# The stages ahead of the attention heads put in another order, in a kernel for a macaron block on eight cores

## The chip, the cores and the metric

The kernel runs on one Trainium2 chip, on all eight of its cores; cores 0 to 3 are one die and 4 to 7 the other. Each core runs the same program on its own share of the data and they do not exchange anything. The metric is the device time of the slowest core in microseconds, as the median of several runs. The engines of a core are TensorE (PE; its weight loads are PEld), VectorE (DVE), ScalarE (ACT), GpSimd (POOL) and SyncE (SP), which here issues all the DMAs.

## The reference, cut to what matters

Two batches of 1024 tokens with 128 features go through half a feed-forward block, attention with 16 heads of 64, and the other half:

```python
def ffn(x, W_r, W_k, W_v, mu_r, mu_k):
    x_prev = shift_by_one_token(x)                  # zeros ahead of the first
    xr = mu_r * x + (1 - mu_r) * x_prev
    xk = mu_k * x + (1 - mu_k) * x_prev
    return sigmoid(xr @ W_r.T) * (square(relu(xk @ W_k.T)) @ W_v.T)

def attention(x, wq, bq, wk, bk, wv, bv, wo, bo):   # H, DK, DV = 16, 64, 64
    q, k = rope(heads(x @ wq.T + bq), heads(x @ wk.T + bk))
    v = heads(x @ wv.T + bv)
    attn = softmax(causal(q @ k.T) / sqrt(DK))
    return merge(attn @ v) @ wo.T + bo

x = x + 0.5 * ffn(layernorm(x), ...)
x = x + attention(layernorm(x), ...)
return x + 0.5 * ffn(layernorm(x), ...)
```

All inputs and the output are float32.

## The kernel before, in words

**Shares.** A batch belongs to four cores. Each core computes the first feed-forward block and the keys for all 1024 tokens of its batch (blocks of 128 rows, plus a ninth, small tile of halo rows), but queries, attention outputs and the last feed-forward block only for its own quarter: 8 pieces of 33 tokens, 264 columns.

**Engine programs.** Each engine has an instruction list written out by hand, and the engines meet at semaphores alone. What stands earlier in an engine's list runs earlier. There is no planner.

**The first feed-forward block** works in three groups: the halo tile (group 0), tiles 0 to 3 (group 1) and tiles 4 to 7 (group 2). VectorE takes the statistics (L587, L590), GpSimd makes the scales (L381, L384), VectorE normalizes (L595), TensorE transposes (L811), ScalarE copies the operands (L469, L470), one of them shifted by a token. TensorE projects keys (L822, L823) and gates (L831, L832); ScalarE applies relu (L487) and sigmoid (L492), VectorE squares (L625), TensorE makes the values (L840). `update_residual` on VectorE scales values by gates (L634, written to XN), adds to X (L637) and takes the statistics of the attention's normalization, whose scales are made on GpSimd and which is applied by VectorE into XN again (L595). Ahead of the first block's products VectorE mixes the weights with mu (L612, L616), and behind that fills the first 32 rows of all key slots of KB with ones (L620).

**Weights.** ScalarE rounds the query and key weights in four steps (L482), when the weights and the biases have landed; GpSimd makes the rests, four subtractions (L409). GpSimd also zeroes the first 32 rows of QB (L391), sets two columns of VO, and prepares the value weights: a copy of a column, a subtraction over all heads and a copy of the biases (L399, L401, L405). TensorE multiplies value and output weights head by head, four groups of four heads (L862), right after the first block; ScalarE copies each group out of PSUM (L504) into VO. Groups use two banks in turn, so the third waits for ScalarE's first copy.

**Into attention.** TensorE transposes the normalized tokens (L811), ScalarE and VectorE split them into a head and a rest (L509, L510, L655, L657). Then come the first six units: for each of the first two quads of heads the queries (264 columns), the keys of the first and of the second half (512 columns). A unit is two fills of a PSUM bank by three matmuls each (L892), in three banks in turn, so that a fill waits for VectorE's products of the third last. VectorE multiplies with the rotation tables (L675), GpSimd adds (L434), ScalarE rounds (L527), GpSimd subtracts (L438). For the unit (0, 2) VectorE does GpSimd's part itself (L686, L690, `rotate_quickly`). SyncE then stacks keys and queries into KS, KB, QS, QB.

**Heads.** Scores are made with KS and QS (L906) and a mask (L916); a running maximum of them (L536, L704) is transposed (L943), reduced (L709), turned to rows (L949) and written into rows of QB (L721). A second matmul adds the rests and, through the rows of ones in KB, the negative maximum (L927). ScalarE takes exponentials (L545), TensorE weighs the tokens (L964) and projects with VO (L978), VectorE adds the output (L736). The four units of each later quad lie between the heads.

**Lines touched:** SyncE's list of loads, GpSimd's list from L391 to L418, ScalarE's waits at L480 and the copies at L504, VectorE's L607 to L637, the waits in `products`, `shift_rows`, and on TensorE `project_keys`, the place of L862, and the waits ahead of the first scores.

Of the kernel before, what the change touches and what calls it, by code (L numbers as in the profile page):

```python
# [14 lines left out]
ALU = mybir.AluOpType  # L15
ACT = mybir.ActivationFunctionType
F32 = mybir.dt.float32
# [47 lines left out]
AUX = 32  # L65
# [42 lines left out]
def macaron(nc, x_in, halo_in, w_in, b_in, wv_in, wo_in, bv_in, bo_in, rope_k_in, rope_q_in, wr_t, wk_t, wv_t, mu_in,  # L108
            mask_in, tiles_in, first_in, out):
    ctx = ExitStack()  # L110
    with ctx:
# [45 lines left out]
        KB = sb("KB", [AUX + DK, K_RING, S], F32R)  # L157
        QS = sb("QS", [P, Q_RING, NQ], F32R)
        QB = sb("QB", [AUX + DK, Q_RING, NQ], F32R)
# [5 lines left out]
        wvo = parts_k[0:DK, 1, :, :].rearrange("p a n -> p (a n)").rearrange("p (a h e) -> p a h e", a=2, h=H)  # L165
        bv = sb("bv", [DK, H])
# [21 lines left out]
        tables_loaded = sem("tables_loaded")  # L188
        constants_set = sem("constants_set")
        identity_ready = sem("identity_ready")  # L190
# [101 lines left out]
        def _(sp):  # L292
# [8 lines left out]
            sp.dma_start(b_all[:, :, :], b_in).then_inc(weights_loaded, 16)  # L301
            for n, source in enumerate((wv_in, wo_in)):
                sp.dma_start(wvo[:, n, :, :], source).then_inc(value_weights_loaded, 16)
            sp.dma_start(bv[:, :], bv_in).then_inc(value_weights_loaded, 16)
            sp.dma_start(rope_q[:, :, :], rope_q_in).then_inc(tables_loaded, 16)
            sp.dma_start(rope_k[:, :, :], rope_k_in).then_inc(tables_loaded, 16)
# [3 lines left out]
            sp.dma_start(bo[:, :], bo_in).then_inc(mask_loaded, 16)  # L310

            def stack_queries(g):

                sp.wait_ge(part_rests_ready, 2 * pool_units(g, UNIT_Q))
                for h in range(QUAD):
                    rows = slice(HALF * h, HALF * (h + 1))
                    sp.dma_start(q_dram[g, h].rearrange("a p n -> p a n"),
                                 parts_q[rows, :, :]).then_inc(q_stored, 16)
                sp.wait_ge(q_stored, 16 * QUAD * (g + 1))
                if g >= 2:  # L320

# [6 lines left out]
                sp.dma_start(QB[AUX:AUX + DK, slots, :].bitcast(F32), rests).then_inc(q_loaded[g % 2], 16)  # L328

            def stack_keys(h):  # L330
# [16 lines left out]
                for a in range(2):  # L347
                    sp.dma_start(KB[AUX + HALF * a:AUX + HALF * (a + 1), slot, :].bitcast(F32),
                                 parts_k[rows, g % 2, a, :]).then_inc(kb_loaded[slot], 16)
# [20 lines left out]
        def _(pool):  # L370
            pool.memset(ident[:, :], 0.0).then_inc(constants_set, 1)
            pool.memset(neg_half[:, :], -0.5).then_inc(constants_set, 1)
            pool.memset(eps[:, :], EPS).then_inc(constants_set, 1)
            pool.wait_ge(constants_set, 3)
# [12 lines left out]
            for g in range(3):  # L387
# [3 lines left out]
            pool.memset(QB[0:AUX, :, :].bitcast(F32), 0.0).then_inc(aux_set, 1)  # L391
# [3 lines left out]

            pool.wait_ge(value_weights_loaded, 48)
            pool.tensor_copy(wv_first[:, :], wvo[:, 0, :, 0]).then_inc(value_weights_ready, 1)  # L399
            pool.wait_ge(value_weights_ready, 1)  # L400
            pool.tensor_tensor(wvo[:, 0, :, :], wvo[:, 0, :, :],  # L401
                               wv_first[:, :].unsqueeze(2).to_broadcast([DK, H, E]),
                               ALU.subtract).then_inc(value_weights_ready, 1)
            pool.wait_ge(value_weights_ready, 2)
            pool.tensor_copy(wvo[:, 0, :, 0], bv[:, :]).then_inc(value_weights_ready, 1)  # L405
# [6 lines left out]
            weight_rests(0)  # L412
            norm_scale(1, 0, GROUP_TILES[0], rows_of(1, GROUP_TILES[0][0]))
            norm_scale(1, 1, GROUP_TILES[1], rows_of(1, GROUP_TILES[1][0]))
            weight_rests(1)
            weight_rests(2)
            norm_scale(1, 2, GROUP_TILES[2], rows_of(1, GROUP_TILES[2][0]))
            weight_rests(3)  # L418
# [40 lines left out]
        def _(act):  # L459
            def operands(g):  # L460
# [7 lines left out]
                else:  # L468
                    act.activation(XT[:, GROUP_COLS[g]], PS[:, g, :], ACT.Copy)  # L469
# [10 lines left out]
            act.wait_ge(weights_loaded, 32)  # L480
# [21 lines left out]
            for g in range(QUADS):  # L502
                act.wait_ge(vo_summed, g + 1)
                act.activation(VO[:, QUAD * g:QUAD * (g + 1), 0:E],  # L504
                               PS[:, 4 + g % 2, :].rearrange("p (h e) -> p h e", e=E), ACT.Copy).then_inc(vo_ready, 1)
# [48 lines left out]
            for unit in FIRST_UNITS[:-2]:  # L554
                round_unit(*unit)
# [28 lines left out]
        def _(dve):  # L584
# [22 lines left out]
            normalize(0, 2, *group(0, 2), X, XN)  # L607


# [4 lines left out]
            for n, place in enumerate((FFN_K, FFN_R)):  # L614
                dve.wait_ge(weights_mixed, n + 1)
                dve.tensor_tensor(ffn_w[:, place + 1, :], ffn_w[:, place + 1, :], ffn_w[:, place, :],  # L616
                                  ALU.subtract).then_inc(weights_mixed, 1)


            dve.memset(KB[0:AUX, :, :].bitcast(F32), 1.0).then_inc(keys_ones_set, 1)  # L620

# [6 lines left out]
            def update_residual(g):  # L628
# [5 lines left out]
                dve.scalar_tensor_tensor(out=XN[rows, places, :], in0=values, scalar=0.5, in1=XN[rows, places, :],  # L634
                                         op0=ALU.mult, op1=ALU.mult).then_inc(halves_ready, 1)
                dve.wait_ge(halves_ready, g + 1)
                dve.tensor_tensor(X[rows, places, :], X[rows, places, :], XN[rows, places, :],  # L637
# [22 lines left out]
            def products(g, u, half):  # L660

                n, cols = unit_no(g, u), slice(0, unit_cols(u))
                fill = 2 * n + half
                if n >= 2 and half == 0:

                    before = divmod(n - 2, UNITS)
                    if before == QUICK_UNIT:
                        dve.wait_ge(quick_rests_ready, 2)
                    else:
                        dve.wait_ge(part_rests_ready, 2 * pool_units(*before))  # L670
# [42 lines left out]
            def shift_rows(h):  # L713

                slot = h % Q_RING
                if h == 0:
                    dve.wait_ge(aux_set, 2)
# [3 lines left out]
                dve.tensor_tensor(QB[0:QTILES, slot, :].rearrange("p (t n) -> p t n", n=QT),  # L721
# [17 lines left out]
            dve.wait_ge(tables_loaded, 32)  # L739
            dve.wait_ge(weight_rests_ready, QUADS)  # L740
# [61 lines left out]
        def _(pe):  # L802
# [15 lines left out]
            def project_keys(g):  # L818
                cols = GROUP_COLS[g]
                n = cols.stop - cols.start  # L820
                pe.wait_ge(operands_copied, g + 1)
                pe.matmul(PS[:, 3 + g, 0:n], ffn_w[:, FFN_K, :], XT[:, cols], start=True, stop=False)  # L822
# [33 lines left out]
            pe.wait_ge(value_weights_ready, 3)  # L856
            for g in range(QUADS):
                if g >= 2:
                    pe.wait_ge(vo_ready, g - 1)
                for k in range(QUAD):  # L860
                    h = QUAD * g + k
                    done = pe.matmul(PS[:, 4 + g % 2, k * E:(k + 1) * E], wvo[:, 0, h, :], wvo[:, 1, h, :],  # L862
                                     start=True, stop=True)
                done.then_inc(vo_summed, 1)
# [104 lines left out]
            def project_out(h):  # L969
                pe.wait_ge(weighted_copied, h + 1)  # L970
                if h == 0:
                    pe.wait_ge(vo_ready, QUADS)

# [8 lines left out]
            for unit in FIRST_UNITS:  # L982
# [3 lines left out]
            pe.wait_ge(keys_ones_set, 1)  # L986
# [149 lines left out]
```

## Time and profile before

| what | value |
|---|---|
| median of 3 runs | 187.49 us (187.31 to 188.33) |
| span of the profiled execution, slowest core (3) | 184.7 us |
| spans of the eight cores | 181.2 to 184.7 us |
| PE busy | 150.0 us (81%) |
| PEld busy | 132.3 us (72%) |
| DVE busy | 127.9 us (69%) |
| ACT busy | 62.1 us (34%) |
| POOL busy | 67.6 us (37%) |
| mean granted TensorE clock, cores 0 to 7 | 0.85 to 0.88 |

The span runs from the first to the last instruction of the core; the device time of a run also holds what lies around it. Of the profiled execution the profile gives the span, 184.7 us; the median of the timed runs is 2.8 us above it. Busy time counts an engine's instructions, not its waits, and is an average over stages that differ. The granted clock is TensorE's, as a share of full speed: 1.0 is 2.4 GHz and 0.5 is 1.2 GHz.

### The profile page before, as it was taken

The numbers are of one execution on the slowest core, as the hardware profiler recorded it, in microseconds if no ns is written. First come the engines' busy times: TensorE is split into PE (matmuls) and PEld (weight loads), VectorE is DVE, ScalarE is ACT, GpSimd is POOL, SyncE is SP. The second block draws the span as 40 slices with busy tenths as digits, with TensorE's granted clock in tenths as the row PEclk, the third lists the DMA queues.
The fourth block names the chain that finished last, engine by engine and source line by source line (L and its number), as shares of the span: only waits on it lengthen the run. The fifth ranks groups of instructions, "written<-read, shape, count | busy, mean of one in ns | idle before, by whom it ended". The sixth has DMA issues, their size and how long they took to land.

```text
span 184.7 us, 2971 instructions; the slowest of 8 cores (181.2 to 184.7 us)
## 1 busy us (share of the span) xinstructions
PE 150.0 (81%) x981; PEld 132.3 (72%) x981; DVE 127.9 (69%) x348; ACT 62.1 (34%) x140; POOL 67.6 (37%) x80
## 2 busy tenths in 40 slices
PE   0269939959419698999999999999999999994191
PEld 0145739936217597988999999899999999993181
DVE  0878888659995884569887889967766676524302
ACT  3046211431222365042264324346324334240110
POOL 3620496605929728022868305296000000000200
PEclk9999985557955555599999999999999999999558
DMA  3899910000489994399874999947869300000001
GB/s 123 240 172 215 389 64 5 0 0 0 117 207 224 214 204 126 75 252 245 206 166 126 252 241 206 226 112 157 200 146 211 73 4 0 0 0 0 4 0 29
DMA packets 12834, 24.15 MB, mean 131 GB/s; under 512 B 2728, under 2 KB 8979, under 8 KB 12435
## 3 DMA queue, kind: packets, MB, share of 16 engines
q1 hardware_dynamic: 12819, 23.96, 54.6%
q8 instruction: 8, 0.13, 0.3%
q14 instruction: 7, 0.06, 0.1%
HBM read 8.93 MB, written 2.43 MB: 62 GB/s over the span
## 4 chain that ended last, share of the span: by engine, by line
PE 62%; DVE 14%; DMA 7%; POOL 6%; issue 4%; SPq 3%; ACT 1%; POOLq 0%; DVEq 0%
PE PS L964 21%; PE PS L927 8%; PE PS L892 8%; PE PS L906 7%; DMA bv<-in_bv 7%; PE PS L978 6%; DVE rt L675 4%; PE PS L943 3%; DVE XN L595 2%; PE PS L949 2%; POOL parts_k L401 2%; DVE rt L686 2%; PE PS L916 2%; DVE early L704 1%; POOL rstd L384 1%
## 5 line engine op out<-in xcount | busy, mean ns | idle before, releaser
L964 PE MATMUL PS<-early,XN 128*128 128x264 f32 (+7 forms) x256 | 46.8, 319 | 0.0
L704 DVE TENSOR_TENSOR early<-PS,early 128x231 f32<-128x231 f32 (+6 forms) x112 | 32.8, 293 | 12.4 <-PE PS L916 7.8
L964 PEld LDWEIGHTS PS<-early,XN 128*128 128x128 f32 x256 | 38.7, 196 | 2.0
L434 POOL TENSOR_TENSOR rt<-rt 128x512 f32<-128x512 f32 (+1 forms) x22 | 23.4, 1084 | 21.1 <-DVE rt L675 21.1
L906 PE MATMUL PS<-QS,KS 128*128 128x264 f32 (+7 forms) x128 | 28.7, 330 | 0.0
L545 ACT ACTIVATE early<-PS 128x496 f32<-128x496 f32 (+1 forms) x48 | 21.0, 502 | 16.5 <-PE PS L927 16.5
L675 DVE SCALAR_TENSOR_TENSOR rt<-PS,b_all,rope_k 128x512 f32<-128x512 f32 x32 | 22.2, 744 | 2.0 <-PE PS L892 1.8
L906 PEld LDWEIGHTS PS<-QS,KS 128*128 128x128 f32 x128 | 22.1, 216 | 1.1 <-issue 0.6
L892 PE MATMUL PS<-xs,ws 128*128 128x512 f32 x48 | 16.7, 479 | 5.1 <-DVE rt L675 5.1
L438 POOL TENSOR_TENSOR parts_k<-rt,parts_k 128x512 f32<-128x512 f32 x14 | 18.0, 1306 | 7.0 <-ACT parts_k L527 7.0
L536 ACT ACTIVATE early<-PS 128x264 f32<-128x264 f32 x16 | 6.2, 390 | 38.8 <-PE PS L916 38.8
L927 PE MATMUL PS<-QB,KB 96*128 96x264 f32 (+7 forms) x128 | 18.7, 292 | 0.2 <-DVE QB L721 0.2
L927 PEld LDWEIGHTS PS<-QB,KB 96*128 96x128 f32 x128 | 17.3, 208 | 0.4 <-issue 0.3
L453 POOL TENSOR_TENSOR var_eps<-mv,eps 88x3 f32<-88x3 f32 x1 | 0.2, 188 | 43.5 <-DVE mv L782 43.5
L892 PEld LDWEIGHTS PS<-xs,ws 128*128 128x128 f32 x48 | 10.0, 230 | 7.8 <-DVE rt L675 6.2
L709 DVE TENSOR_REDUCE neg_max<-PS 88x3 f32<-88x384 f32 x16 | 8.9, 553 | 9.2 <-PE PS L943 9.2
L978 PE MATMUL PS<-VO,Y 128*88 128x130 f32 x96 | 14.0, 282 | 1.3 <-DVE XQ L736 1.3
L736 DVE SCALAR_TENSOR_TENSOR XQ<-PS,recip,XQ 88x128 f32<-88x128 f32 x48 | 13.8, 341 | 1.0 <-POOL XQ L449 0.5
L811 PE MATMUL PS<-ident,XN 128*128 128x128 f32 (+2 forms) x18 | 5.0, 418 | 10.0 <-DVE XN L595 10.0
L978 PEld LDWEIGHTS PS<-VO,Y 128*88 128x88 f32 x96 | 10.9, 158 | 1.5 <-issue 1.5
L527 ACT ACTIVATE parts_k<-rt 128x512 fp32r<-128x512 f32 x16 | 9.6, 626 | 6.2 <-POOL rt L434 4.0
L595 DVE TENSOR_SCALAR XN<-X,mv,rstd 128x128 f32<-128x128 f32 (+2 forms) x18 | 9.4, 665 | 2.9 <-POOL rstd L384 2.6
(101 smaller groups left out, 207.3 us busy)
## 6 DMA issues: line engine op xcount, KB each, us to landing
KS<-parts_k SPq DMA_DIRECT2D x64, 128.0 KB, 3.0
KB<-parts_k SPq DMA_DIRECT2D x32, 128.0 KB, 2.8
q_scratch<-parts_q SPq DMA_DIRECT2D x16, 132.0 KB, 2.4
QS<-q_scratch SPq DMA_DIRECT2D x8, 264.0 KB, 4.3
rope_k<-in_rope_k SPq DMA_DIRECT2D x1, 2048.0 KB, 18.1
QB<-q_scratch SPq DMA_DIRECT2D x4, 264.0 KB, 4.8
rt<-in_w SPq DMA_DIRECT2D x1, 1024.0 KB, 6.0
rope_q<-in_rope_q SPq DMA_DIRECT2D x1, 528.0 KB, 13.8
```

Source lines behind the costliest of these rows:

```text
L434: pool.tensor_tensor(place[:, 2 * half, :], place[:, 2 * half, :], place[:, 3 - 2 * half, :], ALU.add).then_inc(sums_ready, 1)
L438: pool.tensor_tensor(unit_parts(g, u, 2 + half), place[:, 2 * half, :], unit_parts(g, u, half), ALU.subtract).then_inc(part_rests_ready, 1)
L545: act.activation(PT[:, h % 2, PART_START[part]:PART_START[part] + n], PS[:, bank_of(h, part), 0:n], ACT.Exp).then_inc(exps_ready, 1)
L595: done = dve.tensor_scalar(target[rows, t, :], source[rows, t, :], mv[rows, t, 0:1], rstd[rows, t:t + 1], ALU.subtract, ALU.mult)
L675: dve.scalar_tensor_tensor(out=rt[:, n % 2, 2 * half + k, cols], in0=PS[:, fill_bank(fill), cols], scalar=b_all[:, g, what:what + 1], in1= ...
L704: dve.tensor_tensor(place, PS[:, bank_of(h, part), start:start + cols_of(b)], place, ALU.max).then_inc(max_steps, 1)
L736: dve.scalar_tensor_tensor(out=XQ[:, t, :], in0=bank[:, t, 0:E], scalar=recip[:, h % 2, t:t + 1], in1=XQ[:, t, :], op0=ALU.mult, op1=ALU.a ...
L892: done = pe.matmul(place, weights[:, a, :], tokens[:, b, :], start=(n == 0), stop=(n == 2))
L906: pe.matmul(bank[:, start:start + cols_of(b) + extra(b)], KS[:, slot, b * P:(b + 1) * P], QS[:, h % Q_RING, b * PITCH - extra(b):], start= ...
L927: done = pe.matmul(bank[:, start:start + cols_of(b) + extra(b)], KB[:, slot, b * P:(b + 1) * P], QB[:, h % Q_RING, b * PITCH - extra(b):], ...
L964: done = pe.matmul(PS[:, Y_BANK, b * PITCH:NQ], XN[:, b, :], PT[:, h % 2, col:col + cols_of(b)], start=(b == 0), stop=(b == PARTS[2][-1][0]))
L978: done = pe.matmul(PS[0:QT, PROJ_BANK, t * OUT_PITCH:(t + 1) * OUT_PITCH], Y[:, h % 2, t * QT:(t + 1) * QT], VO[:, h, :], start=True, stop ...
```

## The change

SyncE loads in another order: value weights and their biases ahead of the query and key biases, the output weights behind the rotation tables; the loads get semaphores of their own, and each user waits for its own. ScalarE rounds the weights when they have landed. The rows of ones in KB become three rows (64 to 66, behind the 64 rows of rests), copied by a DMA from a small tile that GpSimd sets early; QB's memset is gone, and the maxima go to rows 64 to 66. GpSimd makes three of four weight rests ahead of the attention's scales and prepares the value weights behind the last scale, in four pieces. VectorE mixes the weights ahead of the last normalization of group 2, and `update_residual` writes the scaled values back to PSUM and adds them from there. TensorE's first key matmul waits for one of the two operands only. The value products stand behind the first three units, in banks 3 and 4, and ScalarE's copies of them behind the rounding of these three units.

```diff
-AUX = 32
+AUX = DK
...
-        KB = sb("KB", [AUX + DK, K_RING, S], F32R)
+        KB = sb("KB", [DK + QTILES, K_RING, S], F32R)
...
-        QB = sb("QB", [AUX + DK, Q_RING, NQ], F32R)
+        QB = sb("QB", [DK + QTILES, Q_RING, NQ], F32R)
...
+        ones = sb("ones", [QTILES, S])
...
             sp.dma_start(w_raw, w_in).then_inc(weights_loaded, 16)
-            sp.dma_start(b_all[:, :, :], b_in).then_inc(weights_loaded, 16)
-            for n, source in enumerate((wv_in, wo_in)):
-                sp.dma_start(wvo[:, n, :, :], source).then_inc(value_weights_loaded, 16)
+            sp.dma_start(wv, wv_in).then_inc(value_weights_loaded, 16)
             sp.dma_start(bv[:, :], bv_in).then_inc(value_weights_loaded, 16)
-            sp.dma_start(rope_q[:, :, :], rope_q_in).then_inc(tables_loaded, 16)
-            sp.dma_start(rope_k[:, :, :], rope_k_in).then_inc(tables_loaded, 16)
+            sp.dma_start(b_all[:, :, :], b_in).then_inc(biases_loaded, 16)
+            sp.dma_start(rope_q[:, :, :], rope_q_in).then_inc(query_table_loaded, 16)
+            sp.dma_start(rope_k[:, :, :], rope_k_in).then_inc(key_table_loaded, 16)
+            sp.dma_start(wo, wo_in).then_inc(value_weights_loaded, 16)
...
+            sp.wait_ge(keys_ones_set, 1)
+            sp.dma_start(KB[DK:DK + QTILES, :, :].bitcast(F32), ones[:, :].unsqueeze(1).to_broadcast([QTILES, K_RING, S])
+                         ).then_inc(ones_loaded, 16)
...
+            pool.memset(ones[:, :], 1.0).then_inc(keys_ones_set, 1)
             pool.wait_ge(constants_set, 3)
...
-            pool.memset(QB[0:AUX, :, :].bitcast(F32), 0.0).then_inc(aux_set, 1)
...
-            pool.wait_ge(value_weights_loaded, 48)
-            pool.tensor_copy(wv_first[:, :], wvo[:, 0, :, 0]).then_inc(value_weights_ready, 1)
-            pool.wait_ge(value_weights_ready, 1)
-            pool.tensor_tensor(wvo[:, 0, :, :], wvo[:, 0, :, :],
-                               wv_first[:, :].unsqueeze(2).to_broadcast([DK, H, E]),
-                               ALU.subtract).then_inc(value_weights_ready, 1)
-            pool.wait_ge(value_weights_ready, 2)
-            pool.tensor_copy(wvo[:, 0, :, 0], bv[:, :]).then_inc(value_weights_ready, 1)
...
-            weight_rests(0)
+            for g in range(QUADS - 1):
+                weight_rests(g)
             norm_scale(1, 0, GROUP_TILES[0], rows_of(1, GROUP_TILES[0][0]))
             norm_scale(1, 1, GROUP_TILES[1], rows_of(1, GROUP_TILES[1][0]))
-            weight_rests(1)
-            weight_rests(2)
+            weight_rests(QUADS - 1)
             norm_scale(1, 2, GROUP_TILES[2], rows_of(1, GROUP_TILES[2][0]))
-            weight_rests(3)
+
+            pool.wait_ge(value_weights_loaded, 48)
+            pool.tensor_copy(wv_first[:, :], wv[:, :, 0]).then_inc(value_weights_ready, 1)
+            pool.wait_ge(value_weights_ready, 1)
+            for g in range(QUADS):
+                heads = slice(QUAD * g, QUAD * (g + 1))
+                pool.tensor_tensor(wv[:, heads, :], wv[:, heads, :],
+                                   wv_first[:, heads].unsqueeze(2).to_broadcast([DK, QUAD, E]),
+                                   ALU.subtract).then_inc(value_weights_ready, 1)
+            pool.wait_ge(value_weights_ready, 1 + QUADS)
+            pool.tensor_copy(wv[:, :, 0], bv[:, :]).then_inc(value_weights_ready, 1)
...
-            act.wait_ge(weights_loaded, 32)
+            act.wait_ge(weights_loaded, 16)
...
-            for g in range(QUADS):
-                act.wait_ge(vo_summed, g + 1)
-                act.activation(VO[:, QUAD * g:QUAD * (g + 1), 0:E],
-                               PS[:, 4 + g % 2, :].rearrange("p (h e) -> p h e", e=E), ACT.Copy).then_inc(vo_ready, 1)
...
-            for unit in FIRST_UNITS[:-2]:
+            for unit in FIRST_UNITS[:UNITS]:
+                round_unit(*unit)
+            for g in range(QUADS):
+                act.wait_ge(vo_summed, g + 1)
+                act.activation(VO[:, QUAD * g:QUAD * (g + 1), 0:E],
+                               PS[:, 3 + g % 2, :].rearrange("p (h e) -> p h e", e=E), ACT.Copy).then_inc(vo_ready, 1)
+            for unit in FIRST_UNITS[UNITS:-2]:
                 round_unit(*unit)
...
-            normalize(0, 2, *group(0, 2), X, XN)
...
             dve.wait_ge(ffn_weights_loaded, 16 * 4)
...
+            normalize(0, 2, *group(0, 2), X, XN)
...
-            dve.memset(KB[0:AUX, :, :].bitcast(F32), 1.0).then_inc(keys_ones_set, 1)
...
-                dve.scalar_tensor_tensor(out=XN[rows, places, :], in0=values, scalar=0.5, in1=XN[rows, places, :],
+                dve.scalar_tensor_tensor(out=values, in0=values, scalar=0.5, in1=XN[rows, places, :],
                                          op0=ALU.mult, op1=ALU.mult).then_inc(halves_ready, 1)
                 dve.wait_ge(halves_ready, g + 1)
-                dve.tensor_tensor(X[rows, places, :], X[rows, places, :], XN[rows, places, :],
+                dve.tensor_tensor(X[rows, places, :], values, X[rows, places, :],
                                   ALU.add).then_inc(residual_updated, 1)
...
+                if n == 0 and half == 0:
+                    dve.wait_ge(biases_loaded, 16)
+                    dve.wait_ge(query_table_loaded, 16)
+                if n == 1 and half == 0:
+                    dve.wait_ge(key_table_loaded, 16)
+
+                    dve.wait_ge(weight_rests_ready, QUADS)
...
+                if g:
+                    pe.wait_ge(tokens_copied, g)
+                else:
+                    pe.wait_ge(operands_copied, 1)
+                pe.matmul(PS[:, 3 + g, 0:n], ffn_w[:, FFN_K, :], XT[:, cols], start=True, stop=False)
                 pe.wait_ge(operands_copied, g + 1)
-                pe.matmul(PS[:, 3 + g, 0:n], ffn_w[:, FFN_K, :], XT[:, cols], start=True, stop=False)
...
-            pe.wait_ge(value_weights_ready, 3)
-            for g in range(QUADS):
...
-            for unit in FIRST_UNITS:
+            for unit in FIRST_UNITS[:UNITS]:
+                for half in range(2):
+                    project(*unit, half)
+            pe.wait_ge(value_weights_ready, 2 + QUADS)
+            for g in range(QUADS):
+                if g >= 2:
+                    pe.wait_ge(vo_ready, g - 1)
+                for k in range(QUAD):
+                    h = QUAD * g + k
+                    done = pe.matmul(PS[:, 3 + g % 2, k * E:(k + 1) * E], wv[:, h, :], wo[:, h, :],
+                                     start=True, stop=True)
+                done.then_inc(vo_summed, 1)
+            for unit in FIRST_UNITS[UNITS:]:
                 for half in range(2):
                     project(*unit, half)
             pe.wait_ge(mask_ready, 2)
-            pe.wait_ge(keys_ones_set, 1)
+            pe.wait_ge(ones_loaded, 16)
```

## Rows read from the trace of the kernel before

**Rows 1.** The head of the profile's page: span, instructions, range of the cores.
```profile
span 184.7 us, 2971 instructions; the slowest of 8 cores (181.2 to 184.7 us)
```

**Rows 2.** The chain of waits, core 3: start us, us, what.
```profile
7.08 13.57 DMA bv<-in_bv
20.98 3.61 POOL parts_k L401
```

**Rows 3.** Time lines of core 3, 7 to 38 us: start, us, engine, line, operation, count.
```profile
7.38 1.11 DVE L595 TENSOR_SCALAR XN<-X,mv,rstd 128x128 f32<-128x128 f32 x4
8.64 2.48 DVE L595 TENSOR_SCALAR XN<-X,mv,rstd 128x128 f32<-128x128 f32 x4
11.43 0.48 DVE L616 TENSOR_TENSOR ffn_w<-ffn_w 128x128 f32<-128x128 f32 x2
12.92 4.33 DVE L620 MEMSET KB<- 32x5120 f32 x1 [1.01 <-issue]
15.56 2.19 ACT L482 ACTIVATE ws<-rt 128x512 fp32r<-128x512 f32 x4 [2.16 <-DMA b_all<-in_b]
20.56 0.69 DVE L634 SCALAR_TENSOR_TENSOR XN<-PS,XN 128x512 f32<-128x512 f32 x1
21.29 3.85 DVE L637 TENSOR_TENSOR X<-X,XN 128x512 f32<-128x512 f32 x1
27.42 1.01 POOL L384 TENSOR_TENSOR rstd<-var_eps,neg_half 128x4 f32<-128x4 f32 x1
28.40 2.48 POOL L409 TENSOR_TENSOR ws<-rt,ws 128x512 fp32r<-128x512 f32 x2
28.46 3.02 DVE L595 TENSOR_SCALAR XN<-X,mv,rstd 128x128 f32<-128x128 f32 x4 [0.92 <-POOL rstd L384]
28.95 7.19 PE L862 MATMUL PS<-parts_k 64*128 64x128 f32 x32
31.06 0.60 ACT L504 ACTIVATE VO<-PS 128x512 f32<-128x512 f32 x1 [6.40 <-PE PS L862]
32.12 0.69 DVE L637 TENSOR_TENSOR X<-X,XN 128x512 f32<-128x512 f32 x1
35.33 1.27 POOL L409 TENSOR_TENSOR ws<-rt,ws 128x512 fp32r<-128x512 f32 x1
35.40 2.17 DVE L595 TENSOR_SCALAR XN<-X,mv,rstd 128x128 f32<-128x128 f32 x4 [1.40 <-POOL rstd L384]
```

**Rows 4.** Time line of core 3, 40 to 63 us, the same columns.
```profile
40.64 1.66 PE L892 MATMUL PS<-xq,ws 128*128 128x264 f32 x6 [1.89 <-issue]
46.49 0.60 PE L892 MATMUL PS<-xq,ws 128*128 128x264 f32 x3 [0.43 <-DVE rt L675]
49.26 0.96 PE L892 MATMUL PS<-xs,ws 128*128 128x512 f32 x3 [0.68 <-DVE rt L675]
52.44 0.63 ACT L527 ACTIVATE parts_k<-rt 128x512 fp32r<-128x512 f32 x1 [1.04 <-DVE rt L686]
53.71 1.68 DVE L675 SCALAR_TENSOR_TENSOR rt<-PS,b_all,rope_q 128x264 f32<-128x264 f32 x4
54.65 4.21 PE L892 MATMUL PS<-xs,ws 128*128 128x512 f32 x9 [4.43 <-DVE rt L675]
60.13 2.41 DVE L704 TENSOR_TENSOR early<-PS,early 128x231 f32<-128x231 f32 x7 [2.10 <-ACT early L536]
```

**Rows 5.** Stretches of core 3: PE, PEld, DVE, ACT, POOL busy; clock, DMA share, GB/s.
```profile
28.90:36.20 7.30, 7.30 (x34) 7.03 (x33) 5.83 (x15) 1.81 (x4) 4.03 (x5) 0.50 0.00 1
40.60:46.00 5.40, 5.36 (x18) 4.05 (x18) 4.07 (x8) 0.85 (x2) 2.44 (x4) 0.71 0.00 0
50.00:54.60 4.60, 0.22 (x1) 0.00 (x0) 4.51 (x7) 1.26 (x2) 1.85 (x2) 0.57 0.69 149
54.60:58.90 4.30, 4.25 (x10) 3.00 (x11) 3.43 (x6) 0.85 (x2) 3.43 (x5) 0.50 1.07 247
```

**Rows 6.** Time line of core 2, TensorE: its first projection.
```profile
38.50 1.66 PE L892 MATMUL PS<-xq,ws 128*128 128x264 f32 x6 [1.90 <-issue]
```

More of the change, by code:

```diff
@@ L165, in macaron @@
         wvo = parts_k[0:DK, 1, :, :].rearrange("p a n -> p (a n)").rearrange("p (a h e) -> p a h e", a=2, h=H)
+        wv, wo = wvo[:, 0, :, :], wvo[:, 1, :, :]
+        ones = sb("ones", [QTILES, S])
         bv = sb("bv", [DK, H])
@@ L187, in macaron @@
         mask_loaded = sem("mask_loaded")
-        tables_loaded = sem("tables_loaded")
+        biases_loaded = sem("biases_loaded")
+        query_table_loaded = sem("query_table_loaded")
+        key_table_loaded = sem("key_table_loaded")
+        ones_loaded = sem("ones_loaded")
         constants_set = sem("constants_set")
+        tokens_copied = sem("tokens_copied")
         identity_ready = sem("identity_ready")
@@ L327, in stack_queries @@
                 sp.dma_start(QS[DK:P, slots, :].bitcast(F32), heads).then_inc(q_loaded[g % 2], 16)
-                sp.dma_start(QB[AUX:AUX + DK, slots, :].bitcast(F32), rests).then_inc(q_loaded[g % 2], 16)
+                sp.dma_start(QB[0:DK, slots, :].bitcast(F32), rests).then_inc(q_loaded[g % 2], 16)
             def stack_keys(h):
@@ L347, in stack_keys @@
                 for a in range(2):
-                    sp.dma_start(KB[AUX + HALF * a:AUX + HALF * (a + 1), slot, :].bitcast(F32),
+                    sp.dma_start(KB[HALF * a:HALF * (a + 1), slot, :].bitcast(F32),
                                  parts_k[rows, g % 2, a, :]).then_inc(kb_loaded[slot], 16)
@@ L468, in operands @@
                 else:
-                    act.activation(XT[:, GROUP_COLS[g]], PS[:, g, :], ACT.Copy)
+                    act.activation(XT[:, GROUP_COLS[g]], PS[:, g, :], ACT.Copy).then_inc(tokens_copied, 1)
                     act.activation(XP[:, GROUP_COLS[g]].rearrange("p (i j) -> p i j", j=PIECE)[:, :, 1:PIECE],
@@ L715, in shift_rows @@
                 slot = h % Q_RING
-                if h == 0:
-                    dve.wait_ge(aux_set, 2)
                 dve.wait_ge(max_rows_ready, h + 1)
@@ L720, in shift_rows @@
                     dve.wait_ge(shifted, score_no(h - Q_RING, 3))
-                dve.tensor_tensor(QB[0:QTILES, slot, :].rearrange("p (t n) -> p t n", n=QT),
+                dve.tensor_tensor(QB[AUX:AUX + QTILES, slot, :].rearrange("p (t n) -> p t n", n=QT),
                                   PS[0:QTILES, MAX_BANK, 0:QT].unsqueeze(1).to_broadcast([QTILES, QTILES, QT]),
@@ L737, in add_output @@
                                              in1=XQ[:, t, :], op0=ALU.mult, op1=ALU.add).then_inc(outputs_added, 1)
-            dve.wait_ge(tables_loaded, 32)
-            dve.wait_ge(weight_rests_ready, QUADS)
             for unit in FIRST_UNITS[:-1]:
@@ L853, in _ @@
             project_values(2)
-            pe.wait_ge(value_weights_ready, 3)
-            for g in range(QUADS):
[L858 to L864, printed above, removed]
             for g in range(3):
@@ L972, in project_out @@
                     pe.wait_ge(vo_ready, QUADS)
+                    pe.wait_ge(aux_set, 1)
                 pe.wait_ge(products_ready, 2 * fills_until(h + 2))
```

## The prediction

> **What bounds the kernel now.** I read the spans of the cores first, then the chain of waits, then the time line of the first 60 us engine by engine, then the clock by stretches. The slowest core, core 3, spans 184.7 us, the shortest 181.2 [rows 1]. The timed runs have a median of 187.49 us, so 2.8 us lie around the profiled span; I make the sum on the span of core 3 and add 2.8. From about 73 us on the chain of waits is TensorE work of the heads, nearly unbroken, and nothing in the change takes columns from it (the second score matmuls contract over 67 rows instead of 96, but stream the same columns: I count nothing for it, and bound it by nothing on either side). So the time can only move ahead of the heads. I follow two marks: the first projection (40.64 in [rows 4]) and the first running maximum of head 0 (60.13 in [rows 4]).
>
> What delays the first mark: the chain runs through the load of `bv`, which lands at 20.7, and the GpSimd subtraction of 3.6 us behind it [rows 2]. While that runs, VectorE's residual add (two SBUF inputs) takes 3.85 us against 0.69 for the same shape later [rows 3]. The same pairing shows at 28.46: two normalizations end only with the two GpSimd subtractions (2.48 us) beside them, and four take 3.02; with one beside them 2.17; with none 1.11 [rows 3]. TensorE's value products (7.19 us) end at 36.14, just ahead of the last normalization (35.40 + 2.17), so they had to move too if that was to come earlier.
>
> **Front, on core 3.** Before the residual:
> - The zeroing of QB goes: the third normalization falls from 2.48 to 1.11, and starts behind the weight mixing, which took 0.79 of its own (11.12 to 11.91). It ends at 8.49 + 0.79 + 1.11 = 10.4 instead of 11.1; I take 0.6 earlier. TensorE runs on unbroken from there to the residual update at 20.56, so that moves 0.6.
> - The memset of 4.33 us on VectorE [rows 3] ended at 17.25, before anyone waited for VectorE, and is worth nothing by itself (bounds 0 and 0.6, since key squares come soon after). ScalarE rounds the weights at 15.56, when the biases have landed; now it can at 13.4. This is only a cover for the 0.6.
> - The add reads PSUM and X: 0.69 instead of 3.85, minus 3.16. The scaling now writes PSUM; no row has that form, I take the 0.68 of reading it, bounds -0.2 and +0.3.
> - GpSimd's scale for the first four tiles ends at 28.43 [rows 3], 2.1 us behind the statistics (26.3); with the queue free it is 1.3, as for the last tiles (34.0 to 35.36). Minus 0.8.
> - Normalization of tiles 0 to 3: one weight subtraction beside it instead of two, minus 0.9.
> - Normalization of tiles 4 to 7: now the value subtractions, four of 3.60 / 4 = 0.9, are queued right behind GpSimd's last scale. Paired one to one, three of the four normalizations wait for one each: 0.3 + 3 x 0.9 = 3.0 instead of 2.17, plus 0.8. Bounds 1.11 (VectorE gets in between) and 3.9.
>
> Sum: -0.6 - 3.16 - 0.8 - 0.9 + 0.8 = -4.65. The first projection starts at 36.0. GpSimd's preparation of the value weights runs from 30.0 to about 35, and is used only at 41.5: covered by 5 us. The last loads land at about 26, no one waits for them. The ones for KB are a small DMA behind an early memset; SyncE's queue does not stand for it, and it is read past 60.
>
> A rule beside this: the Trainium skill (SBUF — State Buffer, Who interferes with whom) says that VectorE with two SBUF inputs, or in a two-port mode, and GpSimd reading SBUF exclude each other for a whole instruction, and an instruction with one SBUF input does not take part. The residual row agrees, with 3.85 and 0.69. It also says that whoever issues first gets the ports; by that alone the last normalization might pass at 1.11 instead of 3.0, a rival below.
>
> **The value products in their new place.** I go on in the times of before (projection at 40.64), and shift at the end. TensorE finishes the sixth projection fill at 46.1 and does value groups 0 and 1. The four groups took 7.19 us at granted clock 0.50 [rows 3, 5], 1.8 each, so 0.9 each at full clock: done at 47.9. Group 2 needs a bank that ScalarE empties, and ScalarE has that copy behind the rounding of the third unit, which ends at 52.44 + 0.63 = 53.07 [rows 4], because it waits for VectorE's quick rotation. The copy takes 0.6: group 2 starts at 53.7. Before, fills 6, 7 and 8 were done in this gap, at 46.49 to 50.2 [rows 4]. Now they are queued on TensorE behind groups 2 and 3. TensorE has been idle for 5.8 us and is at half clock (it was at 0.57 for 50.0 to 54.6 with 0.22 us of work [rows 5]): 3.6 us for the groups, fill 6 at 57.3, and VectorE, free at 53.71, gets it 1.1 us later, at 58.4, as at the first fill. VectorE stands 4.7 us.
>
> How much of this reaches the second mark? Before, fills 9 to 11 took 54.65 to 58.86 at half clock, 1.4 us each, and the first scores followed; VectorE itself had 2.1 us to spare at 60.13. Now there are six fills (two of 0.8, four of 1.3 at half clock: 6.8 us), from 57.3. All at half clock, the scores start at 64.1, 5.3 later, and the maximum 5.4 later. The clock rose to full some 3 us into the first projections (0.71 over 40.6 to 46.0 [rows 5]); taken so, or a little later, behind 57.3, fill 11 is bound by VectorE's products at 61.9 and then TensorE is fast: the maximum comes 3.4 to 4.3 later. I take 3.9. From there VectorE's own steps lead to the second scores, unchanged, with TensorE at half clock as before.
>
> **Sum.** -4.65 + 3.9 = -0.75 for core 3. The slowest core need not be the same: cores with an early `bv` gained less, core 2 made its first projection at 38.50, 2.1 before core 3 [rows 6], and would make it at about 36 as well, a gain of 2.5 instead of 4.65. I give back 0.4. The time is 187.5 - 0.35, about 187.2.
>
> **Rivals.**
> 1. *Half clock all through* (slower). The clock does not rise in the six fills, as it did not in fills 9 to 11 (0.50 over 54.6 to 58.9 [rows 5]). It decides when the fills end before the rise. For it: that row. Against: six fills are one block, longer than the one in which it rose. -4.65 + 5.4 + 0.4 = +1.15: 188.6; with a normalization of 3.9, 189.2. Chance 0.22.
> 2. *Normalization slips past GpSimd.* 1.11 to 1.5 instead of 3.0: another -1.2 on average: 186.0. For it: first come, first served; against: 28.46, where each was paired. Chance 0.20.
> 3. *Full clock across the gap.* Groups 2 and 3 take 1.8, fills 0.5 to 0.7; VectorE starts again at 56.4 instead of 53.7 and the maximum is late by 1.1 only: -4.65 + 1.1 + 0.4 = -3.15: 184.3. Against: the fall between 50.0 and 54.6. Chance 0.10.
> 4. *Something loaded or prepared is late* (the value weights, the ones): groups 0 and 1 wait too. It decides when GpSimd ends after 41.5; 5 us of cover. 189.5 or more. Chance 0.06.
>
> The Trainium skill (TensorE: Matmul & The Clock Gate, Part 1) says that the default is the halved clock and that sustained activity releases it. By that, groups 2 and 3 would bring the full clock already for fill 6, with the maximum 3.4 late instead of 3.9: 186.7. The rows bear against it for just this work: the value products kept TensorE busy for 7.30 of 7.30 us and the clock stayed at 0.50 [rows 5]. I keep it within the forecast's range.
>
> **Numbers.** Forecast 0.42, of which own range 186.4 to 188.2. A measurement here tells 0.5% (0.94 us) from no change: faster is below 186.55, slower above 188.43. Faster: 0.10 of case 3, 0.16 of case 2, 0.07 of the forecast, 0.33. Slower: 0.16 of case 1, 0.06 of case 4, 0.03 of the forecast, 0.25. Same: the rest, 0.42. The range 185.3 to 189.2 leaves out case 3 and most of case 4.
>
> **What would show it.** Right: the first projection at 35.5 to 36.5 on core 3; the add at 0.69; the last normalization near 3.0; a TensorE gap of some 5 us between value groups 1 and 2, ended by ScalarE; VectorE idle for 4 to 5 us just after the quick rotation; the first maximum within 1.2 us of 60.13 less 0.75. Wrong: no such gap (ScalarE's copy earlier than I read the order), full clock in groups 2 and 3, or a head loop whose own length differs from before.

## The result, and the profile after

The changed kernel takes 187.09 us (median of 19 runs) beside 188.37 us for the kernel before (19 runs in the same rounds). The ratio is 0.9955, with a 95% interval of 0.9934 to 0.9975: faster by 0.45%, or 0.85 us (the two medians differ by 1.28 us). Some runs of most versions here, up to four of six, took longer, with cores at a lower granted clock, and all ratios leave them out. The forecast was 187.2 us, a ratio of 0.9985; the interval of the measurement lies just beyond it. The time lies in the stated range and the sign is the one forecast. By the bound of 0.5% it is "no change", which had the highest chance.

The page of the changed kernel, its head and the busy times:

```profile
span 185.5 us, 2975 instructions; the slowest of 8 cores (182.7 to 185.5 us)
PE 145.6 (78%) x981; PEld 129.6 (70%) x981; DVE 119.4 (64%) x347; ACT 62.3 (34%) x140; POOL 66.9 (36%) x83
```

VectorE is busy for 8.5 us less (127.9 before), yet the slowest core of this one execution spans 0.8 us more than in [rows 1]. So nearly all of the work that left was off the path, or its gain was spent again. The stretch in question, on core 2 (start, us, engine, line, operation):

```profile
8.27 1.11 DVE L605 TENSOR_SCALAR XN<-X,mv,rstd 128x128 f32<-128x128 f32 x4 [0.15 <-POOL rstd L394]
21.15 0.70 DVE L643 SCALAR_TENSOR_TENSOR PS<-PS,XN 128x512 f32<-128x512 f32 x1
21.88 0.69 DVE L646 TENSOR_TENSOR X<-PS,X 128x512 f32<-128x512 f32 x1
25.16 2.05 DVE L605 TENSOR_SCALAR XN<-X,mv,rstd 128x128 f32<-128x128 f32 x4 [0.59 <-POOL rstd L394]
31.13 3.32 DVE L605 TENSOR_SCALAR XN<-X,mv,rstd 128x128 f32<-128x128 f32 x4 [1.40 <-POOL rstd L394]
31.33 4.04 POOL L422 TENSOR_TENSOR parts_k<-parts_k,wv_first 64x512 f32<-64x512 f32 x4
49.38 0.63 ACT L531 ACTIVATE parts_k<-rt 128x512 fp32r<-128x512 f32 x1 [1.05 <-DVE rt L702]
49.91 1.06 ACT L562 ACTIVATE VO<-PS 128x512 f32<-128x512 f32 x2
50.55 3.78 PE L999 MATMUL PS<-parts_k 64*128 64x128 f32 x16 [5.38 <-ACT VO L562]
54.26 1.69 PE L899 MATMUL PS<-xq,ws 128*128 128x264 f32 x6
55.39 1.69 DVE L691 SCALAR_TENSOR_TENSOR rt<-PS,b_all,rope_q 128x264 f32<-128x264 f32 x4 [4.66 <-PE PS L899]
60.94 2.41 DVE L720 TENSOR_TENSOR early<-PS,early 128x231 f32<-128x231 f32 x7 [0.89 <-PE PS L923]
```

The add is 0.69 instead of 3.85 [rows 3]; the last normalization is the long one now, beside the four subtractions of GpSimd. Then the chain of the second stretch (a fill is three matmuls into one bank; fill 6 is the first of the second quad, counted from 0): ScalarE ends the rounding of unit (0, 2) at 50.0, copies, TensorE has been idle for 5.38 us and makes value groups 2 and 3 in 3.78 us, and only then fill 6. VectorE stands for 4.66 us (4.65 or 4.66 on every one of the eight cores), where before it had gone on at once [rows 4].

The two marks of the prediction, read on all eight cores of one execution each (first projection, and first maximum less first projection; means of eight):

| kernel | first projection | from there to the first maximum | first maximum |
|---|---|---|---|
| before | 39.9 (38.5 to 41.0) | 19.4 | 59.3 |
| changed | 36.5 (35.5 to 37.5) | 23.2 | 59.7 |

The front is 3.4 us shorter and the second stretch 3.8 us longer. From the first maximum to the end of the span it is 124.4 us in the mean of eight cores, 124.2 before, so the heads themselves are nearly unchanged. The marks thus show 0.4 us more, the 38 timed runs 0.85 us less. With one profiled execution of each kernel this stays open; in such an execution `x` lands some 1.2 us apart between the cores, and before the change `bv` did so by 3.2 us, which is more than the difference.

### The profile page after: what moved, and what is told of

The parts are those of the page before. It is cut to its first block, busy times and chain, and to the rows that moved or that the text cites. A ratio compares the mean times of both kernels' runs of the same rounds, so it can differ in the third digit from the quotient of the medians.

```text
span 185.5 us, 2975 instructions; the slowest of 8 cores (182.7 to 185.5 us)
## 1 busy us (share of the span) xinstructions
PE 145.6 (78%) x981; PEld 129.6 (70%) x981; DVE 119.4 (64%) x347; ACT 62.3 (34%) x140; POOL 66.9 (36%) x83
## 4 chain that ended last, share of the span: by engine, by line
PE 69%; DVE 18%; POOL 4%; issue 4%; DMA 2%; ACT 1%; POOLq 0%; SPq 0%; DVEq 0%
PE PS L971 22%; PE PS L899 8%; PE PS L934 7%; PE PS L913 7%; PE PS L986 6%; DVE rt L691 4%; DVE XN L605 3%; PE PS L950 3%; DMA X<-in_x 2%; DVE early L720 2%; PE PS L956 2%; PE PS L999 2%; DVE rt L702 2%; POOL rstd L394 2%; PE PS L923 2%
## 5 line engine op out<-in xcount | busy, mean ns | idle before, releaser
L720 DVE TENSOR_TENSOR early<-PS,early 128x231 f32<-128x231 f32 (+6 forms) x112 | 32.8, 293 | 11.1 <-PE PS L923 8.2
L913 PE MATMUL PS<-QS,KS 128*128 128x264 f32 (+7 forms) x128 | 27.1, 316 | 0.0
L913 PEld LDWEIGHTS PS<-QS,KS 128*128 128x128 f32 x128 | 21.0, 203 | 0.3
L934 PE MATMUL PS<-QB,KB 67*128 67x264 f32 (+7 forms) x128 | 18.7, 291 | 0.4 <-DVE QB L735 0.4
L823 PE MATMUL PS<-ident,XN 128*128 128x128 f32 (+2 forms) x18 | 4.5, 382 | 18.0 <-DVE XN L605 18.0
L934 PEld LDWEIGHTS PS<-QB,KB 67*128 67x128 f32 x128 | 17.3, 208 | 0.6 <-issue 0.6
L823 PEld LDWEIGHTS PS<-ident,XN 128*128 128x128 f32 (+2 forms) x18 | 2.9, 193 | 19.0 <-DVE XN L605 11.7
L899 PE MATMUL PS<-xs,ws 128*128 128x512 f32 x48 | 16.1, 475 | 0.0
L750 DVE SCALAR_TENSOR_TENSOR XQ<-PS,recip,XQ 88x128 f32<-88x128 f32 x48 | 13.8, 340 | 1.0 <-POOL XQ L457 0.5
L899 PEld LDWEIGHTS PS<-xs,ws 128*128 128x128 f32 x48 | 10.5, 236 | 1.9
```

The costliest lines, as they stand in the source:

```text
L720: dve.tensor_tensor(place, PS[:, bank_of(h, part), start:start + cols_of(b)], place, ALU.max).then_inc(max_steps, 1)
L750: dve.scalar_tensor_tensor(out=XQ[:, t, :], in0=bank[:, t, 0:E], scalar=recip[:, h % 2, t:t + 1], in1=XQ[:, t, :], op0=ALU.mult, op1=ALU.a ...
L899: done = pe.matmul(place, weights[:, a, :], tokens[:, b, :], start=(n == 0), stop=(n == 2))
L913: pe.matmul(bank[:, start:start + cols_of(b) + extra(b)], KS[:, slot, b * P:(b + 1) * P], QS[:, h % Q_RING, b * PITCH - extra(b):], start= ...
L934: done = pe.matmul(bank[:, start:start + cols_of(b) + extra(b)], KB[:, slot, b * P:(b + 1) * P], QB[:, h % Q_RING, b * PITCH - extra(b):], ...
```

## Experiments

Every version ran beside the kernel before, in other rounds than the changed kernel did. The median of the kernel before was 187.46 us in the rounds of four of them (ScalarE's order, the preparation, both, the add) and 187.96 in those of the other four. A ratio is to the kernel before; a difference to the changed kernel's 187.09 us also holds what changed between the rounds.

**ScalarE's order.** Is VectorE's stall due to where the copies stand in ScalarE's list?

```diff
-            for unit in FIRST_UNITS[:UNITS]:
-                round_unit(*unit)
-            for g in range(QUADS):
+            def copy_values(g):
...
+            round_unit(*FIRST_UNITS[0])
+            round_unit(*FIRST_UNITS[1])
+            copy_values(0)
+            copy_values(1)
+            round_unit(*FIRST_UNITS[2])
+            copy_values(2)
+            copy_values(3)
```

> The changed kernel, with ScalarE's first two copies of the value products moved ahead of the rounding of unit (0, 2), the other two behind it. Theory (the stall is ScalarE's order): value groups 2 and 3 run in TensorE's gap, right behind the second rounding of unit (0, 1), fills 6 to 8 are done before VectorE ends its quick rotation, the idle 4.66 us of VectorE behind it vanish, the first maximum comes 4.0 to 5.0 us earlier and the time falls by 3.9 to 5.0 us (to about 182.5). Rival A (the clock gives it back): the gap on TensorE is still low activity, the clock is at half for the fills and first scores, and only 2 to 3 us are left. Rival B (VectorE waits for something else, a load or a GpSimd rotation): under 1 us.

Measured: 184.06 us, ratio to before 0.9861 (0.9792 to 0.9931). That is 3.0 us below the changed kernel by the medians, short of the 3.9 to 5.0 expected. From the first projection to the first maximum it is 19.9 us in the mean, 3.4 less than in the changed kernel, short of the 4.0 to 5.0 too. Time line of core 3, then two rows of core 6:

```profile
46.18 1.07 ACT L560 ACTIVATE VO<-PS 128x512 f32<-128x512 f32 x2
46.81 2.58 PE L1005 MATMUL PS<-parts_k 64*128 64x128 f32 x16 [1.97 <-ACT VO L560]
49.32 1.69 PE L905 MATMUL PS<-xq,ws 128*128 128x264 f32 x6
50.46 1.69 DVE L697 SCALAR_TENSOR_TENSOR rt<-PS,b_all,rope_q 128x264 f32<-128x264 f32 x4
55.78 0.46 PE L919 MATMUL PS<-QS,KS 128*128 128x264 f32 x2 [1.23 <-DMA KS<-parts_k]
45.37 3.78 PE L1005 MATMUL PS<-parts_k 64*128 64x128 f32 x16 [1.14 <-ACT VO L560]
50.21 1.69 DVE L697 SCALAR_TENSOR_TENSOR rt<-PS,b_all,rope_q 128x264 f32<-128x264 f32 x4 [1.20 <-PE PS L905]
```

On core 3 VectorE goes on at 50.46 with no idle time ahead of it, and on the others its 4.66 us have shrunk to between 0 and 1.2, in the mean 0.45: the stall was ScalarE's order, and rival B falls. Rival A is true in part. On core 6 the two groups ran at a granted clock of 0.50 and took 3.78 us, on core 3 at 0.77 in the mean and 2.58 us, and VectorE still stood 1.20 us on core 6. The rest that is missing is a wait of TensorE's: early now, it waits for the keys of head 0 (on five of eight cores, 0.3 to 1.8 us, in the mean of eight 0.55). That wait was not in anyone's expectation; the stall had hidden it. The two means add up to 1.0 of the 1.2 us by which 3.4 is short of 4.66.

**The preparation held back.** Does the last normalization pay for GpSimd's subtractions?

```diff
+            pool.wait_ge(normalized, 6)
             pool.wait_ge(value_weights_loaded, 48)
```

> The changed kernel, with GpSimd's preparation of the value weights held back until VectorE has done the last normalization. Theory (the four normalizations and the GpSimd subtractions exclude each other): the last normalization falls from 3.32 to about 1.15 us, the first projection comes 2.1 us earlier (34.4 on a core where it was 36.5), the preparation ends at about 37, before the value products need it at 40, and the time falls by 1.8 to 2.3 us. Rival (the splitting of the tokens behind it, or TensorE at half clock, takes the gain): the normalization is short but the first projection less than 1 us earlier, the time the same.

Measured: 184.47 us, ratio 0.986 (0.9824 to 0.9896). The first projection is at 34.1 in the mean, 2.4 earlier than in the changed kernel, and the first maximum 2.3 earlier; the medians differ by 2.6. Expected were 2.1 for the first projection and 1.8 to 2.3 for the time, so it gave a little more. VectorE and GpSimd, core 2:

```profile
29.99 1.12 DVE L606 TENSOR_SCALAR XN<-X,mv,rstd 128x128 f32<-128x128 f32 x4 [1.41 <-POOL rstd L394]
31.44 4.03 POOL L423 TENSOR_TENSOR parts_k<-parts_k,wv_first 64x512 f32<-64x512 f32 x4
```

Four normalizations take 1.12 instead of 3.32, and the subtractions, alone now, take 4.03 as they did beside them: 1.0 each, not the 0.9 I had from dividing the one large instruction. The theory holds. Rival 2 of the prediction (the normalization slips past) does not: on all eight cores of the changed kernel it took 3.32.

**Both.**

> Both edits together, the order on ScalarE and the late preparation on GpSimd. Theory: they lie one behind the other on the path and add up, 6 to 7 us less than the changed kernel, about 180.5. Rival: with the projections 2 us earlier the preparation becomes late for value groups 0 and 1 and the sum is 1 us or more short of the two parts.

Measured: 181.42 us, ratio 0.9693 (0.9637 to 0.9749), 5.7 us below the changed kernel by the medians, a little short of the 6 to 7 expected. First projection at 34.2, first maximum at 54.0 in the mean, 5.7 less. The parts, read at the marks, are 2.4 and 3.4: they add up to 5.8, so the rival (the preparation late) falls. On core 5 TensorE waited 2.23 us for the keys of head 0.

**The prediction's term of 3.16 by itself.** The kernel before, with the residual add alone changed to read PSUM.

```diff
-                dve.scalar_tensor_tensor(out=XN[rows, places, :], in0=values, ...
+                dve.scalar_tensor_tensor(out=values, in0=values, ...
-                dve.tensor_tensor(X[rows, places, :], X[rows, places, :], XN[rows, places, :],
+                dve.tensor_tensor(X[rows, places, :], values, X[rows, places, :],
```

> The kernel before, with the residual add alone changed (scaled values written back to PSUM, added from there). Prediction's term taken by itself: minus 3.16 us. Theory: the add takes 0.69 us, but GpSimd is busy with the value weights and the first weight rest until 26.4 whatever VectorE does, so the scale of tiles 0 to 3 still ends at about 28.4, normalization starts where it did, and the time falls by 0 to 0.4 us only; the 3.16 us came from the new order on GpSimd and the new add together, neither alone.

Measured: ratio 0.9994 (0.9954 to 1.0034), about 0.1 us and within the 0 to 0.4 expected. VectorE and GpSimd, core 1:

```profile
21.72 0.69 DVE L637 TENSOR_TENSOR X<-PS,X 128x512 f32<-128x512 f32 x1
27.68 0.34 DVE L595 TENSOR_SCALAR XN<-X,mv,rstd 8x128 f32<-8x128 f32 x1 [3.51 <-POOL rstd L384]
21.80 3.60 POOL L401 TENSOR_TENSOR parts_k<-parts_k,wv_first 64x2048 f32<-64x2048 f32 x1
27.09 0.55 POOL L384 TENSOR_TENSOR rstd<-var_eps,neg_half 8x1 f32<-8x1 f32 x1
```

The add is short, beside the 3.60 us on GpSimd, and VectorE then stands 3.51 us for the scale that is queued behind it. The wait has changed its name only, and the time is the same. That is so where GpSimd's subtraction begins late, as on this core, the slowest one. On cores 5 to 7, where it began at 18.6 to 18.8, the stretch from the first normalization to the first projection is 29.2 to 29.9 us, against 31.1 to 32.8 on the four cores of the kernel before where it began at 18.1 to 19.2. The other half of the change, GpSimd's new order with the old add, was not run. With nothing beside it the old add takes 0.69 us (32.12 in [rows 3]), and in the changed kernel GpSimd has only the halo tile's scale of 0.55 us beside the add, so its new order may be worth the whole term without the new add.

**The memset put back.**

```diff
             normalize(0, 2, *group(0, 2), X, XN)
+            dve.memset(KB[0:32, :, :].bitcast(F32), 1.0)
```

> The changed kernel, with a memset of ones over 32 rows and 5120 columns of KB put back on VectorE behind the last normalization of the first block (its result is overwritten and not used). Theory (the memset was off the path): it takes 4.3 us and ends at about 16.5, as VectorE's first key square is due at 16.2 and the second at 17.3, and the time changes by 0 to 0.3 us. Rival (removing it is worth its length): plus 1 us or more.

Measured: 187.06 us (187.09 for the changed kernel), ratio to before 0.9972 (0.9936 to 1.0007). The changed kernel's 0.9955 lies within that interval. On core 4 the memset ran from 11.52 to 15.85, and VectorE then waited 0.76 us for ScalarE before the first large key square, at 16.62. The first projection is at 36.2 in the mean (36.5 in the changed kernel), so not later. The memset's 4.33 us of VectorE's work cost nothing that these runs can tell.

**TensorE's order alone.** In the changed kernel, groups 2 and 3 go behind fill 8; `value_products(g)` holds the body of the former loop over the groups.

```diff
+            value_products(0)
+            value_products(1)
+            project(1, 0, 0)
+            project(1, 0, 1)
+            project(1, 1, 0)
+            value_products(2)
+            value_products(3)
+            project(1, 1, 1)
```

> The changed kernel, with only TensorE's order changed: value groups 2 and 3 behind fill 8. ScalarE's order is left, so group 2 still waits for the copy behind the rounding of unit (0, 2). Theory: VectorE gets fills 6 to 8 in time and its idle 4.66 us falls away, but fill 9 now stands behind groups 2 and 3 at half clock and comes some 2.7 us later than it could: the first maximum 1.5 to 2.5 us earlier than in the changed kernel, the time 1.5 to 2.5 us less. Rival (VectorE's stall is all that counts): 4 us or more less.

Measured: 184.62 us, 2.5 less than the changed kernel by the medians, ratio 0.9844 (0.9772 to 0.9917); from first projection to first maximum 21.1 in the mean, 2.1 less than the changed kernel. TensorE, core 3:

```profile
43.77 0.99 PE L899 MATMUL PS<-xq,ws 128*128 128x264 f32 x6
49.43 3.65 PE L998 MATMUL PS<-parts_k 64*128 64x128 f32 x16 [3.48 <-ACT VO L562]
53.02 3.90 PE L899 MATMUL PS<-xs,ws 128*128 128x512 f32 x9
```

Fills 6 and 7 are in time, VectorE's stall there is gone on every core, and yet only about half of the 4.66 us is gained: the groups still wait for ScalarE and now hold up fill 9. The stall alone is not all that counts; what is queued behind the waiting groups counts too.

**Two more steps on top of both.** First the fourth weight rest goes ahead of the attention's scales (the diff shows this step), and then TensorE's order is changed as above as well.

```diff
-            for g in range(QUADS - 1):
+            for g in range(QUADS):
                 weight_rests(g)
...
-            weight_rests(QUADS - 1)
```

> As the last run with both edits (ScalarE's order, late preparation), and GpSimd's fourth weight rest moved ahead of the scales of the attention's normalization, where GpSimd idles. Theory (pairing with GpSimd): the normalization of tiles 0 to 3 falls from 2.04 to about 1.15 us, the first projection comes 0.9 us earlier and so does all behind it, the key load of head 0 too: 0.7 to 1.0 us less than both edits alone, ratio to the kernel before about 0.965. Rival: the front is 0.9 shorter but the load of head 0's keys is paced by the DMA queue, and nothing is left.

> The same three edits, and on TensorE value groups 2 and 3 moved behind the third fill of the second quad (fill 8), into the gap in which TensorE waits for VectorE. Theory: on the cores where the two groups took 3.4 to 3.8 us at half clock VectorE still waited 1.0 to 1.4 us for fill 6; now it waits for nothing anywhere, from first projection to its first products of the second quad about 13.1 - 0.1 us on every core. Rival, and what I think likelier for the time: TensorE's first scores already waited 1.2 to 2.2 us for the key load of head 0, so that VectorE's gain is hidden: within 0.5 us of the run with three edits.

Measured: ratios 0.9652 (0.9578 to 0.9725) and 0.9664 (0.9575 to 0.9752), from three and from two runs of 180.2 to 181.3 us. The marks say more. With the fourth rest moved, the normalization of tiles 0 to 3 takes 1.12 instead of 2.05 on all cores; the first projection is at 33.2, 1.0 earlier; the first maximum is at 53.0 instead of 54.0. By the time alone the step isn't distinguished from both edits (0.9693). With TensorE's order, VectorE's way from the first projection to the second quad's first products is 13.2 us on all eight cores (13.1 before), but the first maximum stays at 53.0, and on six cores the first scores wait for the keys:

```profile
52.33 0.46 PE L919 MATMUL PS<-QS,KS 128*128 128x264 f32 x2 [1.21 <-DMA KS<-parts_k]
```

This is core 1. The wait bears out the rival, at 0.2 to 1.2 us on those six cores. But it is not shown to be the only bound: on cores 0 and 5, where it is absent, the first scores come 18.3 and 18.4 us behind the first projection, no sooner than on the six (18.1 to 19.2), and no run moves the load. The version with both edits and the two on top of it beat both kernels by 2.6 to 3.5%.

## Why the prediction was right, and where its steps missed

- **Front, -4.65 on core 3.** The first projection came at 36.51 there instead of 36.0 and 4.13 earlier than before; `x` had landed 0.28 earlier, so 3.85 by its own steps. The mechanism was right, two terms were mis-sized. The normalization beside the subtractions took 3.32, not 3.0, as a subtraction over four heads takes 1.0. And on core 3 the 0.6 of the earlier entry was nearly lost: from the first normalization to the add it is 13.8 us (7.10 to 20.87) against 13.9 before (7.38 to 21.29). TensorE got to the keys 0.85 sooner there, but it still ran slowly for its gates, as shown below. In the mean of the eight cores the 0.6 did come: from the first normalization to the first scaling of values it is 11.4 us against 12.0. The whole front, from the first normalization to the first projection, is 3.5 us shorter in that mean.
- **The 3.16 of the add** was put down as a term of its own, to the add's new form. It isn't one: by itself the new form is worth nothing in the time (0.9994). It and the 0.8 for GpSimd's free queue are one term of about 4, which needs GpSimd's new order; whether it needs the new add too is not shown. The sum was right because the change makes both.
- **The memset at nothing**: right, as far as the runs can tell, shown by putting it back.
- **The stall of 4.7**: measured 4.66, at the place and for the reason named; the reason is shown by moving ScalarE's copies, which leaves 0.45 of it in the mean, and by moving the groups on TensorE, which leaves none.
- **The maximum 3.9 later**: 3.8 in the mean, 4.0 on core 3. The fills ran at half clock first and then at full, as assumed. Two stretches of core 2, the value groups and the fills behind them (busy times of PE, PEld, DVE, ACT and POOL, clock, DMA share, GB/s):

```profile
50.50:54.30 3.80, 3.75 (x17) 3.53 (x17) 0.23 (x1) 1.08 (x2) 0.00 (x0) 0.50 1.07 226
54.30:60.00 5.70, 5.70 (x20) 4.79 (x20) 4.36 (x8) 1.45 (x3) 2.84 (x4) 0.61 1.04 222
60.00:64.00 4.00, 1.85 (x20) 1.67 (x18) 2.77 (x10) 1.65 (x3) 3.91 (x5) 1.00 1.02 218
```

  Rivals 1 (half throughout) and 3 (full across the gap) both fall by these rows. Rival 4 falls too: value groups 0 and 1 began at 43.12 on this core, right behind the last fill ahead of them. The rule of the Trainium skill (TensorE: Matmul & The Clock Gate, Part 1), that sustained activity releases the clock, agrees with the rise during the fills. The groups, though busy for 3.75 of 3.80 us, did not bring the full clock for fill 6: it stayed at 0.50 from 54.30 to 57.30.
- **The sum, -0.75 on core 3**: by its own steps it is 3.85 less and 4.0 more, so about nothing, and its first maximum came 0.13 earlier. The steps therefore do not give the 0.85 us of the timed runs, and that the forecast of the time fits is luck in part. So is the nearness of 187.09 to 187.2: the kernel before stood at 187.49 in the three runs that the forecast started from and at 188.37 in all nineteen.
- **Slowest core, +0.4**: a guess, and the forecast gain is small because of it. The measured gain is 0.85 us and not 0.3. A likely reason is that the front no longer waits for `bv`, whose landing differs by 3 us between cores (first projection 38.5 to 41.0 before and 35.5 to 37.5 after), and the time is that of the slowest core. Counted from the first normalization, so without `x`, the first projection came after 31.1 to 33.3 us before and after 28.3 to 29.4 now. Core 2, for which the prediction took a gain of 2.5, gained 1.8 so. That the narrower spread is the reason is argued; no run isolates it, and the executions profiled don't decide it.
- **The pairing with GpSimd.** The rule of the Trainium skill (SBUF — State Buffer, Who interferes with whom) agrees with the rows: the add with one SBUF input runs 0.69 beside a subtraction of 3.60. A normalization reads one SBUF tensor too, and waits; that section counts its kind of instruction (`tensor_scalar`) among those that can enter a two-port mode, and no run here shows the mode. First come, first served did not let the normalizations by: each, once one was done, found GpSimd's next instruction started. Two rows of core 3, each one instruction:

```profile
31.32 1.03 POOL L422 TENSOR_TENSOR parts_k<-parts_k,wv_first 64x512 f32<-64x512 f32 x1
31.37 1.08 DVE L605 TENSOR_SCALAR XN<-X,mv,rstd 128x128 f32<-128x128 f32 x1
```

## What to carry to other kernels

A piece of work moved into a gap brings its helpers' places in their queues with it: the products fitted TensorE's gap, but the copies that free their banks stood behind a rounding that waits for the very engine the gap was waiting for. So look up where each helper of the moved work is queued, not only whether its engine is idle. And an instruction stretched by a neighbour is no term of a sum until the neighbour's own queue is followed: shorten it alone, and the wait turns up at what is queued behind the neighbour.

## What was not expected of the hardware

TensorE's recorded clock isn't its speed at the start of the program. The same two key matmuls of 512 columns take 2.06 us at 12.88 and 1.02 at 20.95, while the stretch of the first (core 2 of the changed kernel) has a granted clock of 1.00:

```profile
12.88 2.06 PE L837 MATMUL PS<-early,ffn_w 128*128 128x512 f32 x2
20.95 1.02 PE L837 MATMUL PS<-early,ffn_w 128*128 128x512 f32 x2
12.00:16.00 4.00, 4.00 (x10) 2.03 (x8) 0.00 (x0) 3.16 (x6) 1.37 (x2) 1.00 1.02 195
```

That is the factor of two between 1.2 and 2.4 GHz. When the faster speed comes differs from core to core. The first gates of the changed kernel, on core 7 and on core 3:

```profile
15.36 0.39 PE L847 MATMUL PS<-ffn_w,early 128*8 128x128 f32 x2
15.41 0.60 PE L847 MATMUL PS<-ffn_w,early 128*8 128x128 f32 x2
```

On core 3 they were not fast before 16.95. In the kernel before they were fast from the first, at 16.0 to 16.5, on six cores, core 3 among them, and only from 18.5 on the other two. So on core 3 work brought forward met the slow speed for longer, and its 0.6 us were nearly lost; that the change brings this about in general is not shown, as the mean of the eight cores kept them.
